# A transformer layer on one core: order of quantisation, masks and weights, scalars spread by GpSimd, and a copy of product 1 in a place of its own

**Profile.** The page is one execution under the profiler, slowest core; times in us unless marked ns, Lnnn a source line. Parts: engine busy times, 40 slices in busy tenths (PEclk is TensorE's granted clock), DMA queues, the critical chain, the costliest instruction groups (busy, mean ns, idle before and its releaser), DMA issues.

```text
span 736.5 us, 11429 instructions
## 1 busy us (share of the span) xinstructions
PE 684.3 (93%) x4640; PEld 491.5 (67%) x4640; DVE 557.1 (76%) x648; ACT 291.0 (40%) x401; POOL 114.0 (15%) x175
## 2 busy tenths in 40 slices
PE   0649879999999899999999999999999999999997
PEld 0315334887768788888888888888886444444443
DVE  3777978998889877776777677767789998585247
ACT  1869977777354423233323232323254232100000
POOL 0001000001302332123212321232010212121200
PEclk9878998999999999999999999999999999999999
DMA  7999997999955999999999999998891898999971
GB/s 288 419 376 400 422 420 299 381 422 362 226 94 85 210 211 183 176 194 162 159 177 195 160 162 174 194 159 153 162 184 30 149 187 162 207 191 235 183 144 57
DMA packets 50530, 161.21 MB, mean 219 GB/s; under 512 B 4784, under 2 KB 5040, under 8 KB 42032
## 3 DMA queue, kind: packets, MB, share of 16 engines
q0 software_dynamic: 38528, 88.09, 66.0%
q1 hardware_dynamic: 11952, 72.42, 24.2%
HBM read 246.47 MB, written 2.10 MB: 338 GB/s over the span
## 4 chain that ended last, share of the span: by engine, by line
PE 79%; DVE 11%; ACT 6%; issue 2%; DMA 1%; SPq 0%; DVEq 0%; ACTq 0%
PE bank L540 41%; PE bank L621 22%; PE bank L483 9%; ACT q L702 3%; PE bank L432 3%; PE bank L486 3%; DVE conv L974 1%; PE bank L425 1%; DVE stats L910 1%; DMA small<-in_x_zp 1%; DVE ring L1110 1%; DVE hid_a L1206 1%; DVE L L928 1%; DVE X L994 1%; ACT q L687 1%
## 5 line engine op out<-in xcount | busy, mean ns | idle before, releaser
L540 PE MATMUL bank<-xc,ring 128*128 128x256 f16 x2016 | 222.7, 273 | 2.3 <-ACT quad L797 2.3
L540 PEld LDWEIGHTS bank<-xc,ring 128*128 128x128 f16 x2016 | 197.2, 98 | 25.8 <-issue 3.1
L540 PE MATMUL bank<-xc,ring_odd 128*128 128x256 f16 x1024 | 113.9, 273 | 0.6 <-DVE ring_odd L1113 0.6
L540 PEld LDWEIGHTS bank<-xc,ring_odd 128*128 128x128 f16 x1024 | 100.1, 98 | 12.4 <-DVE ring_odd L1113 0.9
L432 PE MATMUL bank<-conv,xt 128*128 128x512 f16 x256 | 60.7, 400 | 17.4 <-DVE conv L974 17.4
L702 ACT ACTIVATE q<-raw,small 128x2048 uint8<-128x2048 f32 x32 | 64.0, 2083 | 0.1
L432 PEld LDWEIGHTS bank<-conv,xt 128*128 128x128 f16 (+1 forms) x256 | 25.9, 102 | 50.7 <-issue 24.3
L393 POOL DMA_DIRECT2D ring<-in_down x56 | 30.5, 547 | 163.9 <-PE bank L621 142.6
L354 POOL DMA_DIRECT2D ring<-in_gate x28 | 20.3, 726 | 218.0 <-PE bank L540 105.2
L621 PE MATMUL bank<-ring,hid_a 128*128 128x512 f16 x224 | 49.1, 379 | 1.1 <-DVE ring L1279 1.0
L621 PE MATMUL bank<-ring,hid_c 128*128 128x512 f16 x224 | 49.7, 379 | 0.0
(11 more groups left out here) (134 smaller groups left out, 946.8 us busy)
## 6 DMA issues: line engine op xcount, KB each, us to landing
raw<-in_ctx SPq DMA_DIRECT2D x32, 1024.0 KB, 10.5
ring<-in_down POOLq DMA_DIRECT2D x56, 512.0 KB, 7.3
raw<-in_mask_t SPq DMA_DIRECT2D x16, 1024.0 KB, 11.6
raw<-in_w_t SPq DMA_DIRECT2D x15, 1024.0 KB, 9.6
ring<-in_gate POOLq DMA_DIRECT2D x28, 512.0 KB, 10.2
ring<-in_up POOLq DMA_DIRECT2D x28, 512.0 KB, 13.0
ring_odd<-in_gate POOLq DMA_DIRECT2D x26, 512.0 KB, 10.8
ring_odd<-in_up POOLq DMA_DIRECT2D x26, 512.0 KB, 12.9
```

Of the source, the lines that this page charges most:

```text
L540: last = nc.tensor.matmul(to[:, g * 2 * P:(g + 1) * 2 * P], w_block(n, x, p)[:, g, k, :], xc[:, c, k, :, :].rearrange("p h r -> p (h r)"), ...
```

**Starting point.**

| | us |
|---|---|
| median of 3 runs | 739.89 (739.76 to 740.47) |
| the profiled execution's own time | 738.26 |
| its span in the profile | 736.5 |
| PE busy | 684.3 (93%) |
| DVE busy | 557.1 (76%) |
| ACT busy | 291.0 (40%) |
| POOL busy | 114.0 (15%) |
| chain that ended last | PE 79%, DVE 11%, ACT 6%, issue 2%, DMA 1% |

**Computes.**

```python
def layernorm(x): return (x - mean(x)) / sqrt(var(x) + 1e-5)
def fake_quant(v, s, z): return (clip(round(v / s + z), 0, 255) - z) * s

# x: (2, 128, 2048), ctx: (2, 2048, 2048), weight and mask: (2048, 2048)
x = x + fake_quant(layernorm(x), s1, z1) @ fake_quant(ctx, s2, z2)
# a 32x32 block of weight counts where any element of its mask is set
x = x + layernorm(x) @ (weight * block_mask).T
g, u = layernorm(x) @ (gate_t * gate_s[:, None]).T, layernorm(x) @ (up_t * up_s[:, None]).T
x = x + (silu(g) * u) @ (down_t * down_s[:, None]).T   # gate_t, up_t: (7168, 2048), ternary
```

**Modification.** It does six things. The load of x's second batch follows at once on the first. The four scalars come as one element each by ScalarE's queue into a row of zeros, and GpSimd's sum over the partitions spreads them; VectorE works out the constants after batch 0's statistics. Both batches of x are quantised before the first context tile, and the corrections by their row sums stand between context tiles. Mask and weight tiles are loaded in the order of use, VectorE masks weight tile 0 before it adds the first product to batch 1, and TensorE does the identity matmuls and tile 1 of batch 0 around the transposes. In the second group of the feed-forward part, product 1's copy goes to `early_copy`, and some sums of that part come in another order. At the start of the down product, `down_t2` to `down_t4` of the first tile come earlier.

```diff
@@ -115,6 +115,8 @@
             early11 = scope.enter_context(nc.sbuf_tensor("early11", [P, 2 * D], F16))
             scope.enter_context(nc.sbuf_tensor("xt_hi_end", [P, len(SPLIT) * B * P - D], F32))
             early21 = scope.enter_context(nc.sbuf_tensor("early21", [P, 2 * D], F16))
+            scope.enter_context(nc.sbuf_tensor("early21_end", [P, (len(SPLIT) - 12) * B * P], F32))
+            early_copy = scope.enter_context(nc.sbuf_tensor("early_copy", [P, 2, BANK], F32))
         with ExitStack() as scope:
             hid_c = scope.enter_context(nc.sbuf_tensor("hid_c", [P, 7, 8, 2, P], F16))
             scope.enter_context(nc.sbuf_tensor("hid_c_end", [P, 1024], F32))
@@ -139,7 +141,9 @@
 
         bank = [es.enter_context(nc.psum_tensor(f"bank{n}", [P, BANK], F32)) for n in range(8)]
 
+        scalars_zero = sem("scalars_zero")
         scalars_in = sem("scalars_in")
+        scalars_ready = sem("scalars_ready")
         x_in = [sem(f"x_in{b}") for b in range(B)]
         scales_in = sem("scales_in")
         down_s_in = sem("down_s_in")
@@ -260,10 +264,8 @@
 
         @block.sync
         def _(sp):
-            sp.dma_start(X[:, 0, :], x[0]).then_inc(x_in[0], 16)
-            for dst, src in ((s1, x1_scale), (z1, x1_zp), (s2, x2_scale), (z2, x2_zp)):
-                sp.dma_start(dst, src.partition_broadcast(P)).then_inc(scalars_in, 16)
-            sp.dma_start(X[:, 1, :], x[1]).then_inc(x_in[1], 16)
+            for b in range(B):
+                sp.dma_start(X[:, b, :], x[b]).then_inc(x_in[b], 16)
 
 
             def ctx_round(i, first):
@@ -295,8 +297,8 @@
                 sp.wait_ge(*((weight_used, k - 3) if first else (w_lo_ready, k * 2 - 2 * (3 + SPLIT.start))))
                 load_weights(k, s)
 
-            for load, k, s in ((load_mask, 0, 0), (load_mask, 1, 2), (load_weights, 0, 1), (load_mask, 2, 4),
-                               (load_weights, 1, 3), (load_mask, 3, 6), (load_weights, 2, 5)):
+            for load, k, s in ((load_mask, 0, 0), (load_weights, 0, 1), (load_mask, 1, 2), (load_weights, 1, 3),
+                               (load_mask, 2, 4), (load_weights, 2, 5), (load_mask, 3, 6)):
                 sp.wait_ge(ctx_quantised, CTX_TILES - RAW + s + 1)
                 load(k, s)
             load_mask_again(4, 0)
@@ -337,11 +339,15 @@
         @block.gpsimd
         def _(pool):
 
+            nc.gpsimd.memset(small[:, 40:44], 0.0).then_inc(scalars_zero, 1)
             nc.gpsimd.memset(ident[:, :], 0.0).then_inc(ident_ready, 1)
             pool.wait_ge(ident_ready, 1)
             nc.gpsimd.affine_select(out=ident[:, :], in_=ident[:, :], compare_op=ALU.not_equal, fill=1.0,
                                     base=0, pattern=[[-1, P]], channel_multiplier=1).then_inc(ident_ready, 1)
 
+            pool.wait_ge(scalars_in, 64)
+            nc.gpsimd.partition_all_reduce(small[:, 0:4], small[:, 40:44], P,
+                                           bass.bass_isa.ReduceOp.add).then_inc(scalars_ready, 1)
             pool.wait_ge(max_ready, 2)
             nc.gpsimd.partition_all_reduce(small[:, 12:14], small[:, 10:12], P,
                                            bass.bass_isa.ReduceOp.max).then_inc(max_all, 1)
@@ -505,21 +511,20 @@
 
             pe.wait_ge(fp32_ready, 4)
             for j in range(NB):
-                if j == NB - 1:
-                    transposes(1, 4, 1)
                 pe.wait_ge(weight_ready, j + 1)
                 stage2_bank(0, 0, j)
+            for j in range(NB):
+                nc.tensor.matmul(bank[j][:, :], ident[:, :], X[:, 0, j * BANK:(j + 1) * BANK],
+                                 start=False, stop=False)
+            transposes(1, 4, 1)
+            stage2_row_tile(1, 0)
             pe.wait_ge(fp32_ready, 8)
             stage2_row_tile(0, 1).then_inc(weight_used, 1)
-            for k in range(1, KT - 2):
+            stage2_row_tile(1, 1).then_inc(weight_used, 1)
+            for k in range(2, KT - 2):
                 for b in range(B):
                     last = stage2_row_tile(k, b)
                 last.then_inc(weight_used, 1)
-                if k in range(4, 4 + 2 * NB, 2):
-
-                    j = (k - 4) // 2
-                    nc.tensor.matmul(bank[j][:, :], ident[:, :], X[:, 0, j * BANK:(j + 1) * BANK],
-                                     start=False, stop=False)
 
             stage2_row_tile(KT - 2, 0)
             stage2_row_tile(KT - 1, 0)
@@ -702,13 +707,16 @@
                     nc.scalar.activation(ctx8[s % CONV], raw[:, s, :], ACT.Identity, bias=z2,
                                          scale=r2).then_inc(ctx_quantised, 1)
 
+            act.wait_ge(scalars_zero, 1)
+            for n, src in enumerate((x1_scale, x1_zp, x2_scale, x2_zp)):
+                act.dma_start(small[0:1, 40 + n:41 + n], src.unsqueeze(0)).then_inc(scalars_in, 16)
+            root(0, 0)
             act.wait_ge(const_ready, 1)
-            root(0, 0)
             quantise_affine(0)
+            root(1, 1)
             high_halves(0, q1t_at, 0)
+            quantise_affine(1)
             context_round(0, True)
-            root(1, 1)
-            quantise_affine(1)
             context_round(1)
             high_halves(4, q1t_at, 1)
             context_round(2)
@@ -792,9 +800,10 @@
 
             def snapshot1(n, p):
                 act.wait_ge(m1_done, 2 * n + p + 1)
-                if n > 0:
+                if n > 1:
                     act.wait_ge(h1_ready, 2 * (n - 1) + p + 1)
-                nc.scalar.activation(quad_tile(0, p), q_bank[n % 2][p][:, :], ACT.Copy).then_inc(c11_part, 1)
+                to = early_copy[:, p, :] if n == 1 else quad_tile(0, p)
+                nc.scalar.activation(to, q_bank[n % 2][p][:, :], ACT.Copy).then_inc(c11_part, 1)
 
             for p in range(2):
                 snapshot1(0, p)
@@ -810,6 +819,8 @@
                 nc.scalar.activation(xc[:, c, :, 0, :], src, ACT.Copy).then_inc(xs_hi, 1)
             act.wait_ge(x22_copied, 2)
             nc.scalar.activation(xc[:, A22, :, 0, :], x22, ACT.Copy).then_inc(xs_hi, 1)
+            for p in range(2):
+                snapshot1(1, p)
 
             def silu_half(n, i, p):
                 gate_part = quad[:, 2 * i:2 * i + 2, p, 0, 0, :]
@@ -896,15 +907,16 @@
             vec = nc.vector
 
 
-            dve.wait_ge(scalars_in, 64)
-            vec.reciprocal(r1, s1)
-            vec.reciprocal(r2, s2).then_inc(const_ready, 1)
-            vec.tensor_tensor(s12, s1, s2, ALU.mult)
-            then(vec.tensor_scalar(zc2, z2, 0.0, QMAX, ALU.max, ALU.min))
-            then(vec.tensor_scalar(zc2, zc2, ROUND, None, ALU.add))
-            then(vec.tensor_scalar(zc2, zc2, ROUND, None, ALU.subtract))
-            then(vec.tensor_tensor(dz2, z2, zc2, ALU.subtract))
-            then(vec.tensor_tensor(cdz, s12, dz2, ALU.mult))
+            def constants():
+                dve.wait_ge(scalars_ready, 1)
+                vec.reciprocal(r1, s1)
+                vec.reciprocal(r2, s2).then_inc(const_ready, 1)
+                vec.tensor_tensor(s12, s1, s2, ALU.mult)
+                then(vec.tensor_scalar(zc2, z2, 0.0, QMAX, ALU.max, ALU.min))
+                then(vec.tensor_scalar(zc2, zc2, ROUND, None, ALU.add))
+                then(vec.tensor_scalar(zc2, zc2, ROUND, None, ALU.subtract))
+                then(vec.tensor_tensor(dz2, z2, zc2, ALU.subtract))
+                then(vec.tensor_tensor(cdz, s12, dz2, ALU.mult))
 
             def stats_of(b, j):
                 return vec.bn_stats(stats[:, b, 6 * j:6 * j + 6], X[:, b, j * BANK:(j + 1) * BANK])
@@ -948,17 +960,23 @@
                     high = at(b, j, 0)[1]
                     vec.tensor_tensor(to, src, high, ALU.subtract).then_inc(lo_ready, 1)
 
-            def quantise_x(b):
+            def statistics(b):
 
                 dve.wait_ge(x_in[b], 16)
                 for j in range(NB):
                     last = stats_of(b, j)
                 then(last)
                 variance(b)
+
+            def normalise_x(b):
                 inverse_root(b, b, 1.0)
                 normalised(b, slice(0, D)).then_inc(q_affine, 1)
+
+            def centre_x(b):
                 dve.wait_ge(q_affine, 2 * b + 2)
                 vec.tensor_scalar(L[:, b, :], x8[b], z1, None, ALU.subtract).then_inc(q_ready, 1)
+
+            def correct_x(b):
                 dve.wait_ge(q_ready, b + 1)
                 then(vec.reduce_sum(rowsum[b], L[:, b, :], AXX))
                 then(vec.tensor_tensor(rowsum[b], rowsum[b], cdz, ALU.mult))
@@ -1005,10 +1023,18 @@
                 if NB in between:
                     between[NB]()
 
-            quantise_x(0)
+            statistics(0)
+            constants()
+            normalise_x(0)
+            statistics(1)
+            centre_x(0)
+            normalise_x(1)
             low_halves(0, q1t_at, 0)
-            context_round(0, True)
-            quantise_x(1)
+            centre_x(1)
+            context_round(0, True, range(0, 4))
```

(37 more changed lines are left out.)

**Outcome.** Faster: a run takes 0.64% less time than it did.

The kernel after takes 735.1 us (median of 5 runs, 733.85 to 736.83), the kernel before 740.0 us beside it: ratio 0.9936, 95% interval 0.9924 to 0.9949. The medians differ by 4.9 us, where 12.4 us were forecast. The profiled execution took 733.85 us, its span is 732.1 us.

The account below looks back on a forecast made before the run. TensorE was taken to set the time almost everywhere after 20 us. Gains of 3.6 + 3 + 3.4 + 2.8 + 0.3 = 13.1 us, rounded down to 12.4 us, gave 727.5 us, range 721 to 735 us.

Parts of the forecast that it names:

- the term for the new start: Start up to the end of the first product: first context tile about 5 us later, first product ends 3.6 us sooner.
- the price of GpSimd's sum: At the start: GpSimd's reduction that spreads the scalars takes 2.3 us, after its first real operation ends at 13.2 us.
- the scalars at 15.8 us: At the start: the scalars are expected at 15.8 us, and normalisation starts near 17.7 instead of 15.6 us.
- the remote way to a loss: GpSimd's reduction, early at the start, needs some 15 us, delaying batches and transfers behind full raw: 742 us; chance of slower 0.05.
- the stop while batch 1 of x is quantised: In the context-tile stream: quantising both batches first removes a stop of about 8.6 us of ScalarE's time.
- The copy of product 1 to a place of its own: First feed-forward groups: copy no longer waits for the hidden tile; 2.3 us of TensorE's wait and about 0.5 us beside it.
- mask and weight tile 0 ahead of the residual: Between the products: the 4.5 us wait mostly goes and three slow-clock matmuls run faster; 3 us counted for both.
- the identity matmuls in a gap: Around the transposes: four identity matmuls, 0.86 us each in the saturated stretch, move into a gap; 3.4 us gained.
- the reordering at the end: At the end: the reordering is worth little, 0.3 us.
- a nearly full VectorE in the second product: Second product: VectorE is nearly full, so the summed gain of 13.1 us is rounded down to 12.4 us.

**Why the prediction was wrong.**

The direction was right; the size was wrong, 4.9 us instead of 12.4 us, by the term for the new start: the part of the change up to the first context tile, how the scalars arrive and in which order x is quantised.

**The main cause: the order of GpSimd's first two operations.** In the kernel after, GpSimd makes the identity first and then spreads the scalars by a sum over the partitions. The sum takes 0.44 us, but GpSimd stood idle for 9.7 us ahead of it, behind a second pair of configuration instructions, so the scalars came at 21.7 us. With these two operations swapped and nothing else touched, there was one pair only, the sum ran at 7.5 us, when the scalars landed, and the kernel took 721.5 us instead of 735.1 us. With the scalars broadcast by DMA as of old, and all else new, it took 725.3 us. GpSimd's route as it was written thus cost 9.8 us against the old broadcast, two thirds of the 14.7 us that the change brought without it.

The Trainium skill, GPSIMD Engine Reference, Instruction dispatch, says that the first call to a freshly loaded kernel pays about 6 us with no instruction visible in the profile. This trace agrees with the kind of wait and not with its size: 10.05 us (1.24 to 11.29 us) and 9.45 us (11.83 to 21.27 us). With the sum first, GpSimd's idle time lasted 6.5 us and ended with the landing of the scalars. Why it was shorter there was not tried. The transfers at the start do not explain it, for they were nearly the same in both kernels (3.97 and 4.09 MB in the first 12 us), and with the affine select first the wait that began there lasted 10.05 us. That the order of the two operations decides whether it is paid a second time is what the runs add.

**The step that failed: the price of GpSimd's sum, and with it "the scalars at 15.8 us".** The prediction added 2.3 us for the sum behind the affine select. It took them from the kernel before, where the operation ran at 71 us, behind a wait of 58 us for its inputs; a preparation of 10 us fits unseen into that. In the new place the sum cost 9.45 us of idle time behind its configuration instructions and 0.44 us of work, and the scalars came 5.9 us later than reckoned. The signs were there: 12.0 us of idle time ahead of the affine select, ended by nothing that the profile shows, and a second pair of configuration instructions at 13.4 us, right behind it. The prediction named the danger, a slower first reduction, but gave it as the remote way to a loss, with 742 us, and left it out of the sum.

**What followed from it.** The prediction let the first context tile start 5 us later and took 8.6 us off the stream, for the stop while batch 1 of x is quantised; the first product would end 3.6 us sooner. From the kernel before to the kernel after, the first tile moved by 11.0 us (24.4 to 35.4 us) and the last only by 4.5 us (96.9 to 101.4 us), so 6.5 us came off the stream. The forecast for the last tile was thus missed by 8.1 us: 6.0 us are the late start, and 2.1 us were missing from what the stop should have given. Of these, 1.6 us have a cause of their own: the eight slots of `raw` for incoming tiles were full just after 28 us, nothing was moved from 29 to 38 us, and at the end ScalarE waited 1.6 us for context tiles. The prediction spoke of a full `raw` only in its way to a loss.

With the old start put back (scalars by broadcast, constants first, batch 1 of x quantised between context tiles) and the rest of the change kept, the kernel took 729.8 us. So the new start, counted as a gain of 3.6 us, was a loss of 5.3 us. That difference of 8.9 us is more than the whole miss of 7.6 us.

**What was right, and what was luck.** With the scalars broadcast as of old, the new order of the start was worth 4.5 us (725.3 against 729.8 us with the old start). That is near the 3.6 us of the prediction, but by luck, for its parts are others. The prediction had 8.6 us gained from the stop and 5 us lost at the first tile. Measured were 2.6 us from the stop, as ScalarE then waited 4.7 us for tiles that the DMA engines brought without a pause, and 1.9 us gained at the first tile, as the constants no longer stand ahead of batch 0's statistics and batch 0 was normalised at 11.0 instead of 15.6 us.

The copy of product 1 to a place of its own was forecast at 2.8 us; with the reordered sums beside it and nothing else, it gave 2.9 us on the kernel before (737.0 against 739.9 us). For mask and weight tile 0 ahead of the residual, the identity matmuls in a gap and the reordering at the end, 6.7 us were forecast (3, 3.4 and 0.3 us). By subtraction they gave 7.2 us (10.1 us for all but the start, less 2.9 us), but they were not run by themselves, so how the 7.2 us divide is not shown. The first fp32 matmuls show one part of it. This is a stretch of the kernel before (PE busy and count, ..., granted clock, DMA share, GB/s):

```profile
110.00:115.00 5.00, 4.43 (x6) 1.89 (x7) 4.83 (x15) 1.57 (x3) 0.00 (x0) 0.50 1.02 424
```

and this is TensorE's timeline in the kernel after:

```profile
99.79 9.88 PE L438 MATMUL bank<-conv,xt 128*128 128x512 f16 x45
109.50 3.60 PE L492 MATMUL bank<-raw,xt 128*128 128x512 f32 x8
112.94 3.60 PE L517 MATMUL bank<-X,ident 128*128 128x512 f32 x8
117.76 1.99 PE L431 MATMUL bank<-ident,L 128*128 128x128 f32 x16 [1.23 <-DVE L L940]
```

Before, TensorE had waited 4.5 us and was granted 0.50 of its clock (1.2 GHz) when it began; six such instructions took 5.3 us. After, it goes on without a wait and eight take 3.6 us, 0.45 us each instead of 0.88 us, and the eight instructions of the identity matmuls stand where TensorE would wait for the transposes' input: 1.23 us of wait are left behind them. The prediction took 0.7 us off its sum for a nearly full VectorE in the second product. No run tests that term, but nothing was lost there by an earlier stream: with the scalars by broadcast the last context tile came 8.7 us earlier than in the kernel after, and the kernel was 9.8 us shorter.

**What to carry to other kernels.**

A duration read deep inside a kernel, behind a long wait, holds no preparation. Before such an operation is moved to the start, look for idle time that no wait explains ahead of GpSimd's first operations, and for configuration instructions in its queue, and try the most urgent operation first. When the start of a stream moves, compare it with the time at which its buffers are full: past that, every microsecond stops the transfers too. When a stop in a stream is taken away, ask whether the transfers can fill it: of a stop of 8.6 us, 2.6 us were won here once the DMA engines ran without a pause. And small broadcasts ahead of large loads can hold them up: four cost 3 us here.

**What the runs showed of the hardware that was not expected.**

- A pair of configuration instructions ahead of GpSimd's affine select or sum over partitions is followed by some 10 us of idle time in the kernel after (10.05 and 9.45 us). Ahead of the affine select GpSimd's idle time was 12.01 us in the kernel before and 11.75 us with the scalars by broadcast; with the sum first it was at most 6.53 us, up to the landing of its inputs. After the affine select the sum has a second pair, in every kernel measured in that order; after the sum the affine select has none. The difference was 13.6 us of kernel time.
- GpSimd's sum over the partitions of four columns took 0.44 us at 21 us; over two columns, with the maximum, an operation of the same kind took 2.29 us at 71 us in the kernel before and 1.32 us in the kernel after.
- Four broadcasts of one element to 128 partitions held a queue at about 0 GB/s for 3 us between two loads that ran at 437 GB/s.
